# A two-layer convolution sequence on eight cores: the mode products of the first layer in two channel halves

## The chip, the cores and the metric

The kernel runs on the 8 cores of one Trainium2 chip. Each core makes two of the 16 images of the output and reads, beside its own two, the four images on either side, because the first layer smooths over the batch. The metric is the device time in microseconds of the slowest core; the smaller the better. A profile is one execution, taken on the slowest core of that execution.

## The reference

All in float32. x is (16, 64, 128, 128): images, channels, rows, columns.

```python
# layer 0: a spectral convolution on 20 x 20 modes, then a smoothing, then a column mask
x_ht = dht_2d(x)                                     # Hartley transform over rows and columns
out_ht[:, :, :20, :20] = compl_mul2d(x_ht[:, :, :20, :20], w1)   # per mode: 64 channels in, 64 out
y = dht_2d(out_ht) / (128 * 128)
y = gaussian_smoothing_4d(y)                         # radius 4, along images, channels, rows, columns
y = y * (abs(fftfreq(128)) <= 0.25)                  # mask over the columns
# layer 1: a residual block of 3x3 convolutions
o = bn(y, bn0); o = conv3x3(o, w1); o = prelu(bn(o, bn1))
o = bn(conv3x3(o, w2), bn2)
return prelu(o + y)
```

`compl_mul2d` adds, for each of the 400 modes, four channel products of x's mode or its mirrored mode with w1's mode or its mirrored mode.

## The kernel before

**Stages.** (1) *x stage.* x comes in 32 slices, two channels of ten images each, [128 rows x 2560] f32, 1.31 MB, through a ring of five slots. ScalarE rounds a slice to fp32r (`x_hi`), VectorE subtracts for the rest (`x_lo`), both in two halves of five images; TensorE then multiplies with the transform along one axis of the image, which has the batch smoothing in it (`fwd_split`, high part and low part): 20 products of `x_hi` (two per image) and 10 of `x_lo`, all summed in one bank [80 x 256]. ScalarE copies the bank out (`take_rows`), TensorE transposes it (`turn_rows`, one slice later), VectorE puts it into `tbuf`. (2) *Modes.* With all 64 channels in `tbuf`, the transform along the other axis: 20 modes by two functions, 40 f32 products of 128 weight columns (two images by 64 channels) and 92 moving columns, of which 21 are the answer. The 9 outer modes go to bank 5, the 11 inner ones to bank 6. ScalarE copies them to `hbuf`, VectorE and GpSimd form the sums and differences with mirrored modes (`sums_of_mirrored`) in `xx[0]` (outer) and `xx[1]` (inner). (3) *Mix.* 100 f32 products of the mode weights `wmix` (loaded through the ring behind x) with `xx`; the first 40 need `xx[0]`, the rest `xx[1]`. (4) *Channel smoothing, inverse transform, two convolutions*, pipelined over groups of rows on all engines until the stores of the output.

**What sets the order.** Every engine's program is written out by hand and runs in its own order; semaphores are the only ties. All loads stand in SP's queue in one order: the tables of the transform, x slice by slice (a slot is loaded again when `x_lo` of its slice is made), two norm tables, the table of mode functions `f2tab`, the mode weights, the convolution weights, constants. Slices 28 to 31 are loaded in halves (`HALVED = 4`, the last in three pieces), each with its own semaphore, so that a half can be converted when it has landed. Between x and the modes stand small products that are not used (`keep_busy`).

**The lines that the steps touch.** L1028 are the high products, L1034 the low ones, L1008 the transposes, L1016 the unused products, L1048 the modes, L1065 the mix. L521 makes `x_hi`, L778 `x_lo`, L510 copies rows, L768 writes `tbuf`. L530 to L535 copy the modes, L304 and L305 are the sums. L728 to L731 are variances and their reciprocal, L526 the root, L745 to L748 its refinement. L452 to L468 scale and split the convolution weights on GpSimd, L864 is the first thing on VectorE that waits for them.

Of the kernel before, what the change touches and what calls it, by code (L numbers as in the profile page):

```python
# [35 lines left out]
HALVED = 4  # L36
# [9 lines left out]
MODES_WIDE, MIX_WIDE = 92, 112  # L46
# [20 lines left out]
MODES_BANK = (5, 6)  # L67

# [54 lines left out]

def z_bank(b, n):
    return (Z_BANK if b else Z_BANK_FIRST)[n]


def conv_seq_kernel(nc, x, wmix, wconv, pcol, prow, fwd, f2tab, cblur, ytab, lift, rowfun, ident, out):
    with ExitStack() as ctx:
# [28 lines left out]
        f2_sb = sb("f2_sb", [128, 2 * KE * KE + MODES_WIDE], stack=first)  # L158
        prow_sb = sb("prow_sb", [128, 5, 128], stack=first)
# [3 lines left out]
        tbuf = sb("tbuf", [128, NF, B, C], stack=first)  # L163
# [44 lines left out]
        late_in = [[sem(f"late_in{n}_{h}") for h in range(len(LAST_PIECES))] for n in range(HALVED)]  # L208
# [7 lines left out]
        modes_out = sem("modes_out")  # L216
        zeroed = sem("zeroed")
        pool_sums = sem("pool_sums")
# [63 lines left out]
        def x_pieces(n):  # L282


            for h, (i0, i1) in enumerate(LAST_PIECES if n == NX - 1 else X_PIECES):
                landed = (late_in[n - NX + HALVED][h], 16) if n >= NX - HALVED else (x_in[n % XR], 16 * (n // XR + 1))
                yield slice(i0 * XW, i1 * XW), XS * n + h + 1, landed

# [57 lines left out]
        def _(sp):  # L346
            def load(n):

                src = x[n] if n < NX else wmix[:, (n - NX) * XL:(n - NX + 1) * XL]
                if n < NX - HALVED:  # L350
# [5 lines left out]
                for h, (i0, i1) in enumerate(LAST_PIECES if n == NX - 1 else X_PIECES):  # L356
                    part = slice(i0 * XW, i1 * XW)
                    if h < XS:

                        sp.wait_ge(x_lo_ready, XS * (n - XR) + h + 1 + (h > 0 and n - XR == NX - 1))  # L360
                    landed = late_in[n - NX + HALVED][h] if n < NX else w_in[n % XR][h]
# [36 lines left out]
        def _(pool):  # L398

            for cut in range(2):  # L400
                pool.memset(xx[cut][:, :], 0.0)
# [35 lines left out]

            for cut in range(2):

                pool.wait_ge(modes_out, cut + 1)  # L440
# [63 lines left out]
        def _(act):  # L504
# [10 lines left out]
            for n in range(NX):  # L515
# [13 lines left out]
            act.wait_ge(modes_full, 1)  # L529
            act.activation(hbuf[:, 0:OUTER, :], bank[:, MODES_BANK[0], 0:OUTER * KE].rearrange("p (i j) -> p i j", j=KE), ACT.Copy)  # L530
            act.activation(hbuf[:, K:KE, :], bank[:, MODES_BANK[0], 0:KE].rearrange("p (i j) -> p i j", j=KE), ACT.Copy)
            act.activation(hbuf[:, KE - OUTER:K, :], bank[:, MODES_BANK[0], OUTER * KE:(2 * OUTER - 1) * KE].rearrange(  # L532
                "p (i j) -> p i j", j=KE), ACT.Copy).then_inc(modes_out, 1)
            act.wait_ge(modes_full, 2)
            act.activation(hbuf[:, OUTER:KE - OUTER, :], bank[:, MODES_BANK[1], 0:(KE - 2 * OUTER) * KE].rearrange(  # L535
                "p (i j) -> p i j", j=KE), ACT.Copy).then_inc(modes_out, 1)
# [178 lines left out]
        def _(dve):  # L715
# [50 lines left out]
            def take_turned(n):  # L766
                dve.wait_ge(turned, n + 1)
                dve.tensor_copy(tbuf[:, :, :, n * XC:(n + 1) * XC].rearrange("p f b c -> p c b f"),  # L768
# [14 lines left out]
            variances()  # L783
# [3 lines left out]
            for cut in range(2):  # L787

                dve.wait_ge(modes_out, cut + 1)
# [3 lines left out]
                if cut == 0:  # L793
                    refine_root()
# [199 lines left out]
        def _(pe):  # L994

            pe.wait_ge(fwd_hi_ready, 1)
            pe.wait_ge(fwd_lo_ready, 1)
            pe.wait_ge(ident_in, 16)  # L1000

            def turn_rows(n):

                pe.wait_ge(rows_ready, n + 1)
                if n >= 2:
# [11 lines left out]

            for n in range(NX):
                if n >= 2:
# [3 lines left out]
                starts = {part.start // XW: pieces for part, pieces, _ in x_pieces(n)}  # L1023
                for i in range(BI):
                    if i in starts:
                        pe.wait_ge(x_hi_ready, starts[i])
                    for t in range(2):
                        pe.matmul(full, fwd_split[:, t, i * NF:i * NF + BF], x_hi[:, n % 2, i * XW:(i + 1) * XW], start=i + t == 0, stop=False)  # L1028
                if n > 0:
                    turn_rows(n - 1)  # L1030
                for i in range(BI):
                    if i in starts:
                        pe.wait_ge(x_lo_ready, starts[i])
                    last = pe.matmul(full, fwd_split[:, 0, i * NF:i * NF + BF], x_lo[:, n % 2, i * XW:(i + 1) * XW], start=False, stop=i == BI - 1)  # L1034
# [7 lines left out]
            pe.wait_ge(f2_in, 16)  # L1042
            pe.wait_ge(rows_out, NX)
            for bk, modes in zip(MODES_BANK, (OUTER_MODES, INNER_MODES)):
# [377 lines left out]
```

## Time and profile before

| | |
|---|---|
| three runs, median | 337.62 us (337.57 to 337.77) |
| profiled execution | 337.15 us |
| its span, first to last instruction | 335.6 us (cores: 331.7 to 335.6) |
| TensorE busy | 291.9 us, 87% |
| VectorE / ScalarE / GpSimd busy | 240.2 / 210.8 / 101.8 us |
| HBM read, written | 50.87 MB, 8.39 MB |
| chain that ended last | PE 50%, DMA 22%, DVE 10%, issue 5%, ACT 5%, POOL 3% |

The chain is followed back from the last instruction, at each step to what released it. A queued transfer appears in it with all the time that it stood in the queue. Averages over the span say little here: until about 120 us the transfers set the pace, then TensorE does, and after 276 us several engines in turn.

### The profile page before, as it was taken

The page shows a single profiled execution, that of the slowest core. Times are in us where ns is not written, and L with a number is a line of the kernel's source. Part 1 is how long each engine was busy: PE and PEld are TensorE (multiplying, and loading weights), DVE is VectorE, ACT ScalarE, POOL GpSimd, SP SyncE. Part 2 cuts the span into 40 slices and gives each one's busy share as a digit, 9 for nine tenths or more (in the row PEclk, how much of TensorE's full clock was granted, in tenths as well). Part 3 has the DMA queues.
Part 4 walks back from the last instruction along what each step waited for, and adds up shares of the span by engine and source line. Part 5 has one row for each costly group of instructions (what it writes and reads, how often), then busy time and mean ns, then how long its engine had stood idle before and what let it go on. Part 6 is the DMA issues. An engine that isn't in the chain of part 4 may idle for free.

```text
span 335.6 us, 6885 instructions; the slowest of 8 cores (331.7 to 335.6 us)
## 1 busy us (share of the span) xinstructions
PE 291.9 (87%) x2329; PEld 282.3 (84%) x2329; DVE 240.2 (72%) x358; ACT 210.8 (63%) x314; POOL 101.8 (30%) x121
## 2 busy tenths in 40 slices
PE   0499999998998999999999999999999999966700
PEld 0499999997998999899998798999999999966700
DVE  0378889887886888656555448998886888998510
ACT  2476766775775778110125568798998999974610
POOL 8000000000000000022884038476565457772300
PEclk9999999999999999999999999999999999978965
DMA  6999999999999999997000000000000005950097
GB/s 165 331 326 335 341 331 334 342 331 347 340 336 340 332 339 313 338 325 239 4 2 2 1 0 2 2 0 4 2 0 2 0 2 141 223 142 0 20 282 201
DMA packets 9514, 59.70 MB, mean 178 GB/s; under 512 B 1292, under 2 KB 2056, under 8 KB 4872
## 3 DMA queue, kind: packets, MB, share of 16 engines
q1 hardware_dynamic: 9320, 58.21, 54.2%
q10 hardware_dynamic: 160, 1.05, 1.2%
q8 instruction: 20, 0.33, 0.4%
q14 instruction: 14, 0.11, 0.1%
HBM read 50.87 MB, written 8.39 MB: 177 GB/s over the span
## 4 chain that ended last, share of the span: by engine, by line
PE 50%; DMA 22%; DVE 10%; issue 5%; ACT 5%; POOL 3%; POOLq 0%; SPq 0%; DVEq 0%; ACTq 0%
DMA ring<-in_x_dram 22%; PE bank L1206 12%; PE bank L1028 7%; PE bank L1065 7%; PE bank L1147 7%; DVE x_lo L778 5%; PE bank L1183 3%; PE bank L1113 3%; PE bank L1034 3%; PE bank L1048 3%; PE bank L1242 3%; ACT x_hi L521 2%; PE bank L1159 2%; DVE v_lo L890 1%; DVE mixed L815 1%
## 5 line engine op out<-in xcount | busy, mean ns | idle before, releaser
L778 DVE TENSOR_TENSOR x_lo<-ring,x_hi 128x1280 fp32r<-128x1280 f32 (+1 forms) x65 | 92.6, 1466 | 19.4 <-ACT x_hi L521 19.3
L521 ACT ACTIVATE x_hi<-ring 128x1280 fp32r<-128x1280 f32 (+1 forms) x65 | 78.3, 1249 | 38.7 <-DMA ring<-in_x_dram 38.7
L1028 PE MATMUL bank<-x_hi,fwd_split 128*80 128x256 f32 x640 | 82.9, 285 | 17.4 <-ACT x_hi L521 17.3
L1028 PEld LDWEIGHTS bank<-x_hi,fwd_split 128*80 128x80 f32 x640 | 77.4, 151 | 19.7 <-issue 19.5
L1206 PE MATMUL bank<-v_hi,w_hi 128*128 128x256 f32 x144 | 43.5, 302 | 6.0 <-DVE v_lo L890 3.1
L304 POOL TENSOR_TENSOR xx<-hbuf 64x40 f32<-64x40 f32 (+1 forms) x8 | 2.7, 338 | 141.2 <-ACT hbuf L532 138.3
L1034 PE MATMUL bank<-x_lo,fwd_split 128*80 128x256 f32 x320 | 44.6, 286 | 0.0
L1206 PE MATMUL bank<-v_hi,w_lo 128*128 128x256 f32 x144 | 41.5, 288 | 0.0
L1206 PE MATMUL bank<-v_lo,w_hi 128*128 128x256 f32 x144 | 41.4, 288 | 0.0
L632 ACT ACTIVATE obuf<-y,coef 64x256 f32<-64x256 f32 (+2 forms) x51 | 35.8, 702 | 4.2 <-DVE y L919 3.7
L1034 PEld LDWEIGHTS bank<-x_lo,fwd_split 128*80 128x80 f32 x320 | 37.7, 150 | 0.0
L1206 PEld LDWEIGHTS bank<-v_hi,w_hi 128*128 128x128 f32 x144 | 28.3, 197 | 6.9 <-issue 6.5
L413 POOL TENSOR_TENSOR v_f<-act_f 128x512 f32<-128x512 f32 x18 | 21.0, 1167 | 25.5 <-DVE act_f L875 25.5
L1206 PEld LDWEIGHTS bank<-v_lo,w_hi 128*128 128x128 f32 x144 | 28.4, 197 | 0.3
L1206 PEld LDWEIGHTS bank<-v_hi,w_lo 128*128 128x128 f32 x144 | 28.3, 196 | 0.0
L425 POOL TENSOR_TENSOR pq<-m 128x256 f32<-128x256 f32 x18 | 15.9, 882 | 38.6 <-ACT m L660 34.4
L890 DVE TENSOR_TENSOR v_lo<-v_f,v_hi 128x1024 fp32r<-128x1024 f32 x18 | 25.0, 1391 | 1.8 <-ACT v_hi L649 1.4
L875 DVE SCALAR_TENSOR_TENSOR act_f<-neg,coef,bank 128x512 f32<-128x512 f32 x18 | 13.4, 743 | 14.6 <-ACT neg L626 14.6
L1065 PE MATMUL bank<-xx,ring 128*128 128x112 f32 x200 | 22.5, 275 | 0.0
L1065 PEld LDWEIGHTS bank<-xx,ring 128*128 128x128 f32 x200 | 22.4, 192 | 0.0
L768 DVE COPY tbuf<-bank 128x160 f32<-128x160 f32 x32 | 14.5, 454 | 10.1 <-PE bank L1008 9.6
L649 ACT ACTIVATE v_hi<-v_f 128x1024 fp32r<-128x1024 f32 x18 | 19.1, 1062 | 2.3 <-PE bank L1242 1.6
(133 smaller groups left out, 504.8 us busy)
## 6 DMA issues: line engine op xcount, KB each, us to landing
ring<-in_x_dram SPq DMA_DIRECT2D x28, 1280.0 KB, 15.6
out_dram<-obuf SPq DMA_DIRECT2D x14, 512.0 KB, 5.8
ring<-in_wmix_dram SPq DMA_DIRECT2D x10, 640.0 KB, 18.2
ring<-in_x_dram SPq DMA_DIRECT2D x7, 640.0 KB, 14.4
out_dram<-obuf ACTq DMA_DIRECT2D x2, 512.0 KB, 10.1
w_f<-in_wconv_dram SPq DMA_DIRECT2D x1, 768.0 KB
f_sb<-in_f2tab_dram SPq DMA_DIRECT2D x1, 487.0 KB, 15.4
ring<-in_x_dram SPq DMA_DIRECT2D x1, 384.0 KB, 13.8
```

What stands on the lines that cost most here:

```text
L413: pool.tensor_tensor(v[:, :, 0:4:3, :], a[:, :, 0:N].rearrange("p e (h s) -> p e s h", s=2), a[:, :, 2:2 + N].rearrange("p e (h s) -> p e ...
L425: pool.tensor_tensor(pair_part(pq, ne, 0), m1, m2, ALU.add)
L521: act.activation(x_hi[:, n % 2, part], ring[:, n % XR, part], ACT.Copy).then_inc(x_hi_ready, 1)
L632: last = act.activation(dst, src, ACT.Copy, scale=sign)
L649: last = act.activation(v_hi[:, at:at + 4], v_f[:, (G * b + j) % AR], ACT.Copy)
L778: dve.tensor_tensor(x_lo[:, n % 2, part], ring[:, n % XR, part], x_hi[:, n % 2, part].bitcast(F32), ALU.subtract).then_inc(x_lo_ready, 1)
L890: last = dve.tensor_tensor(v_lo[:, at:at + 4], v_f[:, n % AR], v_hi[:, at:at + 4].bitcast(F32), ALU.subtract)
L1028: pe.matmul(full, fwd_split[:, t, i * NF:i * NF + BF], x_hi[:, n % 2, i * XW:(i + 1) * XW], start=i + t == 0, stop=False)
L1034: last = pe.matmul(full, fwd_split[:, 0, i * NF:i * NF + BF], x_lo[:, n % 2, i * XW:(i + 1) * XW], start=False, stop=i == BI - 1)
L1065: last = pe.matmul(flat[:, at:at + MIX_WIDE], ring[:, n % XR, m * 128:(m + 1) * 128], xx[cut][:, x_at:x_at + MIX_WIDE], start=True, stop=True)
L1147: last = pe.matmul(bank[:, z_bank(b, n), 0:12 * NP], w[:, 2 * kh + t, :], v[:, 12 * k + t:12 * k + t + 12, :], start=m == 0, stop=m == len ...
L1206: last = pe.matmul(dst, w[:, 2 * m + t, :], src, start=t == 0 and k == 0 and m == ms[0], stop=t == 1 and k == 2 and m == 2)
```

## The change

- **Modes in two channel halves.** `tbuf` is split into two parts of 32 channels. The first is complete after slice 15; its 40 products (64 weight columns, 48 moving ones) are spread over slices 18 to 27, two modes (four products) ahead of each slice's own. ScalarE copies them out in the course of slices 23 and 29. The second part's 40 products come after the last slice; image 0 of them is copied by ScalarE, image 1 by VectorE.
- **The mode functions** are no longer loaded as a table: six small factors are, after the fourth slice, and GpSimd builds the table.
- **x in pieces.** Slices 0 to 2 and 24 to 31 are loaded in pieces; the first slice stands ahead of the identity in SP's queue, in pieces of 3 and 7 images.
- **Order within a slice.** TensorE takes a piece's high products, then its low ones, then the next piece. The transposes of the slice before stand behind the first piece's high products.
- **Nine products on zeros** ahead of the first slice.
- **VectorE's variances** stand between the sums for `xx[0]` and those for `xx[1]`, the refinement of the root behind both; ScalarE's root stands behind the copies of the modes.

TensorE's program around the end of the x stage, before: the last slice (L1028, L1008, L1034), the unused products (L1016), the modes (L1048), the mix (L1065).

```order
L1028 MATMUL bank<-x_hi,fwd_split 80x256 x20
L1008 MATMUL bank<-ident_sb,rows_sb 128x80 x2
L1034 MATMUL bank<-x_lo,fwd_split 80x256 x10
L1016 MATMUL bank<-x_hi,fwd_split 80x512 x3
L1008 MATMUL bank<-ident_sb,rows_sb 128x80 x2
L1016 MATMUL bank<-x_hi,fwd_split 80x512 x3
L1048 MATMUL bank<-f_sb,tbuf 128x92 x40
L1065 MATMUL bank<-xx,ring 128x112 x100
```

All modes stand between the last slice and the mix. Now the same place on TensorE (L1115 high, L1120 low products, L1075 transposes, L1083 unused ones, L1093 modes, L1144 mix):

```order
L1115 MATMUL bank<-x_hi,fwd_split 80x256 x10
L1075 MATMUL bank<-ident_sb,rows_sb 128x80 x2
L1120 MATMUL bank<-x_lo,fwd_split 80x256 x5
L1115 MATMUL bank<-x_hi,fwd_split 80x256 x6
L1120 MATMUL bank<-x_lo,fwd_split 80x256 x3
L1115 MATMUL bank<-x_hi,fwd_split 80x256 x4
L1120 MATMUL bank<-x_lo,fwd_split 80x256 x2
L1083 MATMUL bank<-x_hi,fwd_split 80x512 x3
L1075 MATMUL bank<-ident_sb,rows_sb 128x80 x2
L1083 MATMUL bank<-x_hi,fwd_split 80x512 x3
L1093 MATMUL bank<-f_sb,tbuf 64x48 x40
L1144 MATMUL bank<-xx,ring 128x112 x100
```

The number of mode products at this place is the same, 40; each is half as wide on the weight side and about half on the moving side. And within the x stage, one of the ten slices from 18 to 27 on TensorE now:

```order
L1093 MATMUL bank<-f_sb,tbuf 64x48 x4
L1115 MATMUL bank<-x_hi,fwd_split 80x256 x10
L1075 MATMUL bank<-ident_sb,rows_sb 128x80 x2
L1120 MATMUL bank<-x_lo,fwd_split 80x256 x5
L1115 MATMUL bank<-x_hi,fwd_split 80x256 x10
L1120 MATMUL bank<-x_lo,fwd_split 80x256 x5
```

Four mode products are new in it; the slice's own 30 products and two transposes are as many as before. VectorE's program behind the last slice, before, from the variances to the first sums for `xx[1]`:

```order
L728 TENSOR_SCALAR var<-pcol_sb 128x1 x3
L730 TENSOR_SCALAR var<-prow_sb 128x128 x2
L731 RECIPROCAL inv<-var 128x259
L304 TENSOR_TENSOR xx<-hbuf 64x2x20
L305 TENSOR_TENSOR xx<-hbuf 64x2x20
```

and now, the same engine behind the last `tbuf` copy, with the copies of the modes (L847) that it did not have:

```order
L847 COPY hbuf<-bank 32x105
L847 COPY hbuf<-bank 32x21
L847 COPY hbuf<-bank 32x84
L339 TENSOR_TENSOR xx<-hbuf 64x2x20
L340 TENSOR_TENSOR xx<-hbuf 64x2x20
```

The variances now come after eight such sums, ahead of the copy and the sums for `xx[1]`.

The diff, cut to its core:

```diff
 LAST_PIECES = ((0, 5), (5, 8), (8, 10))
-HALVED = 4
+FIRST_PIECES = ((0, 3), (3, 10))
+FIRST_HALVED, HALVED = 3, 8
+WARM = 9
-MODES_WIDE, MIX_WIDE = 92, 112
+MODES_WIDE, MIX_WIDE = 48, 112
+CH = C // 2
+MODES_EARLY = {n: (2 * (n - 18), 2 * (n - 18) + 1) for n in range(18, 28)}
+EARLY_OUT = {23: 0, 29: 1}
...
+        def modes_pieces(b, part, cut):
+            rows, src = slice(b * C + part * CH, b * C + (part + 1) * CH), bank[b * CH:(b + 1) * CH, MODES_BANK[cut]]
+            runs = ((OUTER, KE - OUTER, 0),) if cut else ((0, OUTER, 0), (K, KE, 0), (KE - OUTER, K, OUTER))
+            for i0, i1, k0 in runs:
+                yield hbuf[rows, i0:i1, :], src[:, k0 * KE:(k0 + i1 - i0) * KE].rearrange("p (i j) -> p i j", j=KE)
...
             sp.dma_start(fwd_sb[:, :], fwd).then_inc(fwd_in, 16)
+            load(0)
             sp.dma_start(ident_sb[:, :], ident).then_inc(ident_in, 16)
-            for n in range(NX):
+            for n in range(1, NX):
                 load(n)
+                if n == FIRST_HALVED:
+                    sp.dma_start(f2_base[:, :, :], f2tab).then_inc(f2_in, 16)
...
-            sp.dma_start(f2_sb[:, :], f2tab).then_inc(f2_in, 16)
...
+                if n in EARLY_OUT:
+                    act.wait_ge(modes_full, EARLY_OUT[n] + 1)
+                    for b in range(B):
+                        for dst, src in modes_pieces(b, 0, EARLY_OUT[n]):
+                            last = act.activation(dst, src, ACT.Copy)
+                    last.then_inc(early_modes_out, 1)
             take_rows(NX - 1)
+            for cut in range(2):
+                act.wait_ge(modes_full, cut + 3)
+                for dst, src in modes_pieces(0, 1, cut):
+                    last = act.activation(dst, src, ACT.Copy)
+                last.then_inc(modes_out[0], 1)
             act.wait_ge(inv_ready, 1)
             act.activation(root[:, :], inv[:, :], ACT.Sqrt).then_inc(root_ready, 1)
...
-            variances()
             dve.wait_ge(zeroed, 1)
             for cut in range(2):
-                dve.wait_ge(modes_out, cut + 1)
+                dve.wait_ge(modes_full, cut + 3)
+                for dst, src in modes_pieces(1, 1, cut):
+                    last = dve.tensor_copy(dst, src)
+                last.then_inc(modes_out[1], 1)
...
                 for r in range(2):
                     last = sums_of_mirrored(dve, 1 - r, r, cut)
                 last.then_inc(dve_sums, 1)
                 if cut == 0:
-                    refine_root()
+                    variances()
+            refine_root()
...
+            pe.wait_ge(xx_zeroed, 1)
+            for _ in range(WARM):
+                pe.matmul(bank[0:BF, SPARE_BANK, 0:XW], xx[0][:, 0:BF], xx[0][:, 0:XW], start=True, stop=True)
...
+            def form_modes(part, ks):
+                for at_k in ks:
+                    cut = int(at_k >= len(OUTER_MODES))
+                    k = at_k - cut * len(OUTER_MODES)
+                    e = (OUTER_MODES, INNER_MODES)[cut][k]
+                    for f in range(2):
+                        at = (f * KE + e) * KE
+                        last = pe.matmul(bank[0:B * CH, MODES_BANK[cut], k * KE:k * KE + MODES_WIDE],
+                                         tbuf[:, f * K + e % K, part].rearrange("w b c -> w (b c)"),
+                                         f2_sb[:, at:at + MODES_WIDE], start=f == 0, stop=f == 1)
+                    if at_k in (len(OUTER_MODES) - 1, K - 1):
+                        last.then_inc(modes_full, 1)
             for n in range(NX):
+                if n in MODES_EARLY:
+                    if n == 18:
+                        pe.wait_ge(f2_made, 1)
+                        pe.wait_ge(rows_out, 16)
+                    form_modes(0, MODES_EARLY[n])
...
+                for part, pieces, _ in x_pieces(n):
+                    images = range(part.start // XW, part.stop // XW)
+                    pe.wait_ge(x_hi_ready, pieces)
+                    for i in images:
+                        for t in range(2):
+                            pe.matmul(full, fwd_split[:, t, i * NF:i * NF + BF], x_hi[:, n % 2, i * XW:(i + 1) * XW], start=i + t == 0, stop=False)
+                    if n > 0 and part.start == 0:
+                        turn_rows(n - 1)
+                    pe.wait_ge(x_lo_ready, pieces)
+                    for i in images:
+                        last = pe.matmul(full, fwd_split[:, 0, i * NF:i * NF + BF], x_lo[:, n % 2, i * XW:(i + 1) * XW], start=False, stop=i == BI - 1)
                 last.then_inc(x_used, 1)
...
             pe.wait_ge(rows_out, NX)
+            pe.wait_ge(early_modes_out, 2)
+            form_modes(1, range(K))
```

## Rows read from the trace of the kernel before

**Rows 1.** Windows: stretch, length, busy us by engine, clock, DMA share, GB/s.

```profile
80.00:120.00 40.00, 37.00 (x317) 36.36 (x318) 32.82 (x30) 27.71 (x31) 0.00 (x0) 1.00 1.00 339
141.20:150.20 9.00, 9.00 (x81) 9.00 (x82) 5.66 (x17) 0.89 (x4) 2.13 (x8) 1.00 0.98 332
```

**Rows 2.** Timeline of ScalarE, slices 12, 27, 31: start, us, operation, idle before.

```profile
58.91 2.44 ACT L521 ACTIVATE x_hi<-ring 128x1280 fp32r<-128x1280 f32 x2 [1.64 <-DMA ring<-in_x_dram]
...
119.36 2.44 ACT L521 ACTIVATE x_hi<-ring 128x1280 fp32r<-128x1280 f32 x2 [1.53 <-DMA ring<-in_x_dram]
...
132.44 2.70 ACT L521 ACTIVATE x_hi<-ring 128x1280 fp32r<-128x1280 f32 x3
```

**Rows 3.** Chain of waits: start, us, engine and line, records.

```profile
128.33 2.35 PE bank L1028 x20
130.68 0.14 PE bank L1008 x2
...
138.19 1.18 PE bank L1034 x10
...
141.19 9.12 PE bank L1048 x80
150.31 22.36 PE bank L1065 x200
...
177.97 5.00 PE bank L1113 x44
```

**Rows 4.** Timeline of TensorE, slices 18 and 23.

```profile
85.04 2.51 PE L1028 MATMUL bank<-x_hi,fwd_split 128*80 128x256 f32 x20
...
105.42 2.55 PE L1028 MATMUL bank<-x_hi,fwd_split 128*80 128x256 f32 x20 [1.22 <-ACT x_hi L521]
```

**Rows 5.** Groups by shape, TensorE's inverse transform: weights, out, count, busy, mean.

```profile
L1113 PE MATMUL bank<-ytab_sb,ring 128*128 128x136 f32 x36 | 6.6, 284 | 0.0
...
L1113 PE MATMUL bank<-ytab_sb,ring 128*128 128x68 f32 x16 | 2.8, 255 | 0.1
```

**Rows 6.** Timeline, all engines, from the first modes to their sums.

```profile
145.49 0.26 ACT L530 ACTIVATE hbuf<-bank 128x105 f32<-128x105 f32 x1 [0.86 <-PE bank L1048]
...
145.72 0.25 ACT L532 ACTIVATE hbuf<-bank 128x84 f32<-128x84 f32 x1
...
148.12 0.27 POOL L305 TENSOR_TENSOR xx<-hbuf 64x40 f32<-64x40 f32 x1
```

**Rows 7.** Timeline, VectorE and GpSimd, what is moved and what follows.

```profile
140.87 0.70 DVE L728 TENSOR_SCALAR var<-pcol_sb 128x1 f32<-128x1 f32 x3
...
142.34 1.78 DVE L731 RECIPROCAL inv<-var 128x259 f32<-128x259 f32 x1
...
153.08 0.38 POOL L305 TENSOR_TENSOR xx<-hbuf 64x60 f32<-64x60 f32 x1
...
175.79 2.35 POOL L468 TENSOR_TENSOR w_lo<-w_g,w_hi 128x1024 fp32r<-128x1024 f32 x1
...
184.58 0.77 DVE L864 TENSOR_TENSOR u_lo<-u,u_hi 128x588 fp32r<-128x588 f32 x1 [0.81 <-ACT u_hi L586]
```

**Rows 8.** TensorE after idle time: timeline, and the window's clock (third from right).

```profile
177.07 0.91 PE L1089 MATMUL bank<-cblur_sb,mixed 128*128 128x128 f32 x6 [0.82 <-DVE mixed L815]
...
296.69 0.36 PE L1206 MATMUL bank<-v_hi,w_hi 128*128 128x256 f32 x1 [2.96 <-POOL v_lo L491]
...
298.13 0.41 PE L1206 MATMUL bank<-v_hi,w_hi 128*128 128x256 f32 x1
298.35 0.41 PE L1206 MATMUL bank<-v_lo,w_hi 128*128 128x256 f32 x1
...
296.00:300.00 4.00, 3.31 (x18) 3.34 (x19) 3.92 (x6) 2.78 (x4) 3.52 (x6) 0.68 0.64 168
```

**Rows 9.** Windows, x in whole slices, then in halves: GB/s last.

```profile
110.00:120.00 10.00, 9.95 (x88) 9.73 (x86) 8.95 (x9) 6.33 (x9) 0.00 (x0) 1.00 0.99 334
125.00:130.00 5.00, 5.00 (x46) 5.00 (x44) 4.49 (x5) 4.25 (x5) 0.00 (x0) 1.00 0.98 319
```

More of the change, by code:

```diff
@@ L119, with pieces_of, in_pieces, whole_until @@
 BUSY_ROWS, BUSY_TURNED, BUSY_SMOOTHED = 3, 3, 5
+def pieces_of(n):
+    return FIRST_PIECES if n == 0 else LAST_PIECES if n == NX - 1 else X_PIECES
+def in_pieces(n):
+    return n < FIRST_HALVED or NX - HALVED <= n < NX
+def whole_until(n):
+    return sum(not in_pieces(m) for m in range(n % XR, n + 1, XR))
 def z_bank(b, n):
@@ L158, in conv_seq_kernel @@
         f2_sb = sb("f2_sb", [128, 2 * KE * KE + MODES_WIDE], stack=first)
+        f2_base = sb("f2_base", [128, 6, KE], stack=first)
+        f2_part = sb("f2_part", [128, 2, KE, KE], stack=first)
         prow_sb = sb("prow_sb", [128, 5, 128], stack=first)
@@ L162, in conv_seq_kernel @@
         var, inv, root = (sb(n, [128, 3 + 2 * 128], stack=first) for n in ("var", "inv", "root"))
-        tbuf = sb("tbuf", [128, NF, B, C], stack=first)
+        tbuf = sb("tbuf", [128, NF, 2, B, CH], stack=first)
         hbuf = sb("hbuf", [128, KE, KE], stack=first)
@@ L207, in conv_seq_kernel @@
         x_in = [sem(f"x_in{s}") for s in range(XR)]
-        late_in = [[sem(f"late_in{n}_{h}") for h in range(len(LAST_PIECES))] for n in range(HALVED)]
+        piece_in = {n: [sem(f"piece_in{n}_{h}") for h in range(len(pieces_of(n)))] for n in range(NX) if in_pieces(n)}
         w_in = [[sem(f"w_in{s}_{h}") for h in range(XS)] for s in range(XR)]
@@ L215, in conv_seq_kernel @@
         modes_full = sem("modes_full")
-        modes_out = sem("modes_out")
+        modes_out = [sem(f"modes_out_{e}") for e in ("act", "dve")]
+        early_modes_out = sem("early_modes_out")
+        f2_made = sem("f2_made")
         zeroed = sem("zeroed")
+        xx_zeroed = sem("xx_zeroed")
         pool_sums = sem("pool_sums")
@@ L349, in load @@
                 src = x[n] if n < NX else wmix[:, (n - NX) * XL:(n - NX + 1) * XL]
-                if n < NX - HALVED:
+                if n < NX and not in_pieces(n):
                     if n >= XR:
@@ L398, in _ @@
         def _(pool):
-            for cut in range(2):
-                pool.memset(xx[cut][:, :], 0.0)
+            pool.memset(xx[0][:, :], 0.0).then_inc(xx_zeroed, 1)
+            pool.memset(xx[1][:, :], 0.0)
             pool.memset(u[:, :, :], 0.0)
@@ L1022, in _ @@
                 full = bank[0:BF, n % 2, 0:XW]
[L1023 to L1034, printed above, removed]
+                for part, pieces, _ in x_pieces(n):
[9 more added lines that the diff above has]
+                        last = pe.matmul(full, fwd_split[:, 0, i * NF:i * NF + BF], x_lo[:, n % 2, i * XW:(i + 1) * XW], start=False, stop=i == BI - 1)
                 last.then_inc(x_used, 1)
@@ L1038, in _ @@
             keep_busy(BUSY_TURNED)
-            pe.wait_ge(f2_in, 16)
             pe.wait_ge(rows_out, NX)
-            for bk, modes in zip(MODES_BANK, (OUTER_MODES, INNER_MODES)):
-                for k, e in enumerate(modes):
-                    for f in range(2):
-                        at = (f * KE + e) * KE
-                        last = pe.matmul(bank[:, bk, k * KE:k * KE + MODES_WIDE],
-                                         tbuf[:, f * K + e % K, :, :].rearrange("w b c -> w (b c)"),
-                                         f2_sb[:, at:at + MODES_WIDE], start=f == 0, stop=f == 1)
-                last.then_inc(modes_full, 1)
+            pe.wait_ge(early_modes_out, 2)
+            form_modes(1, range(K))
             for i in range(KH):
@@ L1367, in tables @@
     smoothed = smoothed.reshape(N, (BI + B - 1) * NF)
-    f2 = np.pad(f2.reshape(N, 2 * KE * KE), ((0, 0), (0, MODES_WIDE)))
     cb = np.kron(np.eye(2), cb)
```

48 lines of the change are left out of this document (29 added, 19 removed).

## The prediction

> **What bounds the kernel now.** I read the windows by stage first, then the timeline of ScalarE (when a slice of x has landed), TensorE's own timeline, the chain of waits around the end of the x stage, and the timelines of VectorE and GpSimd between that stage and the mix. Up to about 120 us the DMA engines are full (share 1.00, 334 to 339 GB/s) while TensorE has gaps: 37.00 busy of 40 us [rows 1]. Whole slices of x land every 4.03 us: counted back from slice 31, the only one in three pieces, ScalarE's conversion of slice 12 starts at 58.91 and that of slice 27 at 119.36, 60.45 us for 15 [rows 2]. A slice costs TensorE less, 3.68 us: 2.35 for 20 high products, 0.14 for two transposes, 1.18 for 10 low ones [rows 3]. So TensorE waits now and then, as for 1.22 us before slice 23 [rows 4]. From slice 27 it never waits again: the x stage ends at 139.36, behind its last low products [rows 3]. After 1.83 us of the last transposes and unused products, the modes fill 141.19 to 150.31, and the mix starts at 150.31 without a gap [rows 3]. From there the chain runs mostly on TensorE, then through the tail's engines, each step released by work before it; what the mix's start gains or loses, the end gains or loses.
>
> **The change, part by part.**
>
> *Early modes (half the channels).* Each of slices 18 to 27 gets 4 products more, 40 in all, with 64 weight columns and 48 moving ones instead of 128 and 92. One of these f32 products is two records in the trace. Before, a record takes 114 ns (9.12 us by 80), in the mix 112 (22.36 by 200), and in the inverse transform 114 (5.00 by 44) although its moving side runs from 68 to 136 columns [rows 3, 5]. What these share is 128 weight columns, not the moving width, so I read about 112 ns as the price of the weight load. No row has an f32 record with 64 columns. Upper end: nothing is gained, 112 ns. Lower end: the moving side alone; a transpose with 80 columns takes 70 ns [rows 3], so 48 at that rate are 42. A gain below that is excluded, since the 48 columns must still stream. I take 60: half of 112, and a little for what does not shrink; 120 ns a product.
> The page "TensorE: Matmul & The Clock Gate" of the Trainium skill (LDWEIGHTS) puts a weight load at its column count over 1.2 GHz, 107 ns for 128 columns, near the row's 112; by it 64 columns are 53 ns, and the sum below would be a gain of 2.6 us. The same page of the Trainium skill (Wait — 56ns, not 53.3ns?) speaks against so much: with hardware decoding off, the sequencer spends about 62 ns on each matmul, however small; by that the gain would be 1.5 us.
>
> *The end of the x stage.* Slice 18 starts at 85.04 [rows 4]. The 14 slices from there take 14 x 3.68 = 51.52 us of TensorE, and the stage ends 54.32 us later, so 2.80 us are waiting. 40 early products cost 4.80. They use up the 2.80, and the stage becomes TensorE-bound: 85.04 + 51.52 + 4.80 = 141.36, 2.00 later. So finer pieces on the last 8 slices (halves, where 4 had them) buy nothing here: data are there before TensorE is. Taking a piece's low products before the next piece's high ones changes no count; it makes the transposes wait for ScalarE, which copies the rows only after both pieces (2.44 us for the pair [rows 2]), at most some 0.4 us where TensorE is not behind; since it is behind from slice 18 on, nothing.
>
> *The front.* The first slice in pieces and nine products on zeros start TensorE earlier and on the full clock. Worth nothing at the end: a row of the DMA-bound stretch still has TensorE waiting at slice 23 [rows 4]. If the first transfers moved earlier, at most the 0.4 us of one issue is gained; I take 0.
>
> *The last modes.* 40 products stand where 80 records of 114 ns were. The mix needs its first operand: the first 18 products, then evacuation and sums. Before, the first part's 36 records end at 141.19 + 4.10 = 145.29, and GpSimd's last sum ends at 148.39 [rows 6]: 3.10, with 0.1 for the wait 3.2. This was covered by the second part's products. Now it is not: VectorE copies half of the part beside ScalarE, in about the 0.48 us that ScalarE's three copies take [rows 6], so 3.2 stays. Mix after 18 x 0.120 + 3.2 = 5.36 us instead of 9.12: 3.76 saved. TensorE would be through its 40 products at 4.80, 0.56 before.
>
> *What moves past.* VectorE now runs the variances (3.2 us with the 1.78 of the reciprocal [rows 7]) between the two parts' sums, and the root's refinement behind both. The second operand is due 8.9 us after the mix's start (80 of 200 records). From the first part's end its sums take 3.2, the variances 3.2, and copy and sums about 3.2 (GpSimd's second sums end at 153.46 [rows 7], 3.15 after the modes), 9.6 in all, and the mix is 3.2 + 8.9 = 12.1 from there: hidden. If that cover went, each us would be a us of the mix. ScalarE's root waits for the variances ahead of its first copy of the mix, 2 us early. On GpSimd the table of modes is built from small factors, eight operations on 441 columns in the DMA-bound stretch; nothing waits for it before slice 18. Its weight split starts with the last constants and ends at 178.14, while VectorE needs it at 184.58 [rows 7]: a gain up to 6 us stays free. SP loads the table no more; its factors, 128 rows of 126 numbers or 64 KB, go out behind the fourth slice and put the x transfers back by 0.2 us at 339 GB/s [rows 1], which TensorE, behind as it is, does not see; the mix's weights come earlier.
>
> **Sum.** +2.00 - 3.76 = -1.76 us on the profiled execution, 337.15 (span 335.6, 1.55 around it): 335.39. The median of the runs shown is 337.62, 0.47 above; the same difference gives 335.9. With the bounds for a record: 42 ns gives +0.56 and -4.41, 333.8; 112 ns gives +6.16 and -0.16, 343.6. The sum is zero at 58 x p = 8.72, p = 150 ns a product, 75 ns a record.
>
> **Rivals.**
> - *The small products cost too much.* Place: slices 18 to 27. From 75 ns a record the change loses. At 90 ns: stage end +4.40, mix after 7.2 us (-1.92), 340.1; at 112 ns 343.6. For it: no row shows 64 columns, and a transpose still takes 70. Against it: the floor is the same for 68, 92, 112 and 136 moving columns.
> - *The clock falls in the new gap ahead of the mix.* After an idle 2.96 us TensorE's products soon come 0.22 us apart where 256 columns otherwise take 0.118 [rows 3], and the granted clock of 296 to 300 is 0.68, part of it at the 1.2 GHz level: some 15 products, 1.5 us lost [rows 8]. Against it: 0.82 us idle at 177.07 cost nothing of the kind, and the gap that I expect is 0.56. Time 337.4, no change.
> - *The early products fit into waits.* If slices land more evenly or earlier, the stage ends where it did: -3.76, 333.9. For it: landings are uneven, and 37.00 of 40 us leaves 3 us per ten slices; against it: 4.80 are wanted.
> - *Smaller transfers are slower.* 125 to 130 us, when halves were on the way, had 319 GB/s, 110 to 120, with whole slices, 334 [rows 9]: 5%, over four more halved slices 0.8 us. Time 336.7. Against it: the mix's weights, in pieces of the same size, moved at 332 [rows 1].
> The Trainium skill's page "DMA: Bandwidth & Descriptors" (Bandwidth, Measured) speaks for this rival, asking for transfers of at least 1 MiB; the halves of 640 KB are below that, and the weights' 332 GB/s [rows 1] bears it out little.
>
> **How the numbers follow.** Forecast 0.50, its own range 334.9 to 336.9; costly products 0.17; clock 0.12; waits filled 0.13; slower transfers 0.08. What a measurement of this kernel can tell from no change is about 0.2%, 0.68 us: faster is below 336.9, slower above 338.3. Faster: 0.45 of the forecast, 0.13, and half of the transfers, 0.62. Same: 0.05 of the forecast, 0.10 of the clock, 0.04, 0.19. Slower: 0.17 and 0.02, 0.19. The range, 333.7 to 339.0, leaves out the dear end of the first rival and the best end of the third.
>
> **What would show it.** Right: records of the mode products near 60 ns; no waits of TensorE from slice 18; the x stage's last low product near 141.4; the mix 5.4 us behind the first late mode, released by a sum on GpSimd; the clock at 1.00 in the mix. Wrong: a record over 75 ns, TensorE waiting for ScalarE between slices 18 and 31 (then the stage ends earlier than said), the mix waiting for its second operand, or products of 0.2 us in it.

## The result, and the profile after

The change made the kernel slower. Its median is 340.19 us beside 337.57 us (337.00 to 337.77) for the kernel before on the same chip, a ratio of 1.0081 with a 95% interval of 1.0066 to 1.0097. One of its five executions took 357.69 us, with the cores of one die at a lower granted clock than the others, and is left out of the ratio; the other four took 339.77 to 340.25. The prediction was 335.9 us, with a range of 333.7 to 339.0: wrong in sign, and the time is outside the range. The profiled execution took 340.25 us (span 338.6, core 5), against 337.15 (span 335.6, also core 5).

Where the 3.0 us of span come from is read by comparing the start of each stage on TensorE, in its own timeline:

| start on TensorE, us | before | after | later by | of it new in this stage |
|---|---|---|---|---|
| end of the x stage (last low product done) | 139.36 | 144.41 | 5.05 | +5.05 |
| last modes | 141.17 | 146.32 | 5.15 | +0.10 |
| mix | 150.15 | 151.83 | 1.68 | -3.47 |
| inverse transform | 177.81 | 180.33 | 2.52 | +0.84 |
| first convolution | 185.50 | 188.29 | 2.79 | +0.27 |
| span | 335.6 | 338.6 | 3.0 | +0.2 |

Two lines of TensorE's timeline of the kernel before, the mix and the inverse transform (start, busy us, engine, line, operation, tiles, records):

```profile
150.15 22.51 PE L1065 MATMUL bank<-xx,ring 128*128 128x112 f32 x200
...
177.81 5.15 PE L1113 MATMUL bank<-ytab_sb,ring 128*128 128x136 f32 x44
```

And TensorE's timeline of the kernel after, from the last low products (L1120) over the late modes (L1093), the mix (L1144) and the smoothing (L1168) to the inverse transform (L1192) and the first convolution (L1226):

```profile
144.02 0.40 PE L1120 MATMUL bank<-x_lo,fwd_split 128*80 128x256 f32 x2
...
146.32 4.84 PE L1093 MATMUL bank<-f_sb,tbuf 128*64 128x48 f32 x80
151.83 22.55 PE L1144 MATMUL bank<-xx,ring 128*128 128x112 f32 x200 [0.67 <-POOL xx L340]
175.99 4.50 PE L1168 MATMUL bank<-cblur_sb,mixed 128*128 128x128 f32 x38 [1.61 <-DVE mixed L878]
180.33 5.15 PE L1192 MATMUL bank<-ytab_sb,ring 128*128 128x136 f32 x44
...
188.29 0.46 PE L1226 MATMUL bank<-u_hi,w_hi 128*128 128x504 f32 x1 [1.02 <-DVE u_lo L927]
```

The late modes did what was predicted: 80 records in 4.84 us, 60 ns each, and the mix 5.51 us behind the first of them, released by a sum on GpSimd. The loss has two places. One is the x stage, which ends 5.05 us later where 2.00 were expected. The other is the wait of 1.61 us for VectorE's `mixed`, which stands ahead of the whole smoothing. Before, a wait of 0.82 us for `mixed` stood ahead of its last six products [rows 8].

**The x stage.** TensorE's timeline of the kernel after, from the end of slice 17 to the early modes ahead of slice 19, and a change from low to high products without a group between them (L1115 high, L1120 low products, L1075 transposes, L1093 early modes):

```profile
84.71 0.75 PE L1120 MATMUL bank<-x_lo,fwd_split 128*80 128x256 f32 x5
85.39 0.67 PE L1093 MATMUL bank<-f_sb,tbuf 128*64 128x48 f32 x8
85.98 1.40 PE L1115 MATMUL bank<-x_hi,fwd_split 128*80 128x256 f32 x10
87.22 0.30 PE L1075 MATMUL bank<-ident_sb,rows_sb 80*128 80x80 f32 x2
87.32 0.79 PE L1120 MATMUL bank<-x_lo,fwd_split 128*80 128x256 f32 x5
87.95 1.34 PE L1115 MATMUL bank<-x_hi,fwd_split 128*80 128x256 f32 x10
89.13 0.75 PE L1120 MATMUL bank<-x_lo,fwd_split 128*80 128x256 f32 x5
89.81 0.67 PE L1093 MATMUL bank<-f_sb,tbuf 128*64 128x48 f32 x8
...
140.00 0.75 PE L1120 MATMUL bank<-x_lo,fwd_split 128*80 128x256 f32 x5
140.59 1.34 PE L1115 MATMUL bank<-x_hi,fwd_split 128*80 128x256 f32 x10
```

From one early group to the next pass 89.81 - 85.39 = 4.42 us; a slice without one takes 3.68 [rows 3]. A group therefore costs 0.74 us, where its 8 records of 60 ns would be 0.48. The rest is around its edges. Five low products take 0.59 us from start to start ahead of high ones (140.00 to 140.59) but 0.68 ahead of a group (84.71 to 85.39); the group takes 0.59 or 0.60 where 8 records of 60 ns are 0.48; and the ten high products behind it take 1.24 (85.98 to 87.22) instead of 1.18 (87.95 to 89.13). No wait is in it: from slice 18 on TensorE waits for no other engine. Ten groups of 0.74 to 0.75 are 7.45 us. From the first early product to the last low one pass 59.0 us on each of the eight cores, where the prediction had 141.36 - 85.04 = 56.32; the cores differ only in when this stretch begins.

**VectorE and GpSimd.** What makes `mixed` late is seen in two timelines of the kernel after. GpSimd starts on the convolution weights as soon as VectorE has the signs (L795):

```profile
160.24 0.46 POOL L505 TENSOR_TENSOR prow_sb<-prow_sb,root 128x128 f32<-128x128 f32 x1 [2.73 <-DVE prow_sb L795]
160.84 1.82 POOL L507 TENSOR_TENSOR w_f<-w_f,prow_sb 128x768 f32<-128x768 f32 x1
163.14 0.82 POOL L520 CAST w_hi<-w_f 128x768 fp32r<-128x768 f32 x1 [0.48 <-POOL w_f L507]
164.11 1.82 POOL L521 TENSOR_TENSOR w_lo<-w_f,w_hi 128x768 fp32r<-128x768 f32 x1
```

VectorE is then at the coefficients (L810 to L821), operations on a few columns, and reaches its first sum for the smoothing (L878) at 166.01:

```profile
160.27 0.45 DVE L810 TENSOR_TENSOR coef<-root,pcol_sb 128x3 f32<-128x3 f32 x1 [0.17 <-DVE prow_sb L795]
...
161.09 1.59 DVE L812 TENSOR_TENSOR coef<-pcol_sb,coef 128x3 f32<-128x3 f32 x1
...
163.19 0.80 DVE L818 TENSOR_SCALAR u<-u,coef 128x2 f32<-128x2 f32 x1 [0.18 <-DVE coef L814]
...
164.16 1.80 DVE L819 TENSOR_SCALAR yr<-yr,coef 128x2 f32<-128x2 f32 x1
...
166.01 2.14 DVE L878 TENSOR_TENSOR mixed<-bank,diff 64x4 f32<-64x4 f32 x11
```

Three operations on 2 or 3 columns take 1.59, 0.80 and 1.80 us. Their ends, 162.68, 163.99 and 165.96, are those of the GpSimd operations beside them, 162.66, 163.96 and 165.93. A fourth, L810, takes 0.45 and ends with GpSimd's L505. In the kernel before VectorE was through with the coefficients at 155.6, ahead of GpSimd's start at 160.05, and these four took 0.16 to 0.23 us each.

### The profile page after: what moved, and what is told of

It reads as the page before. It is cut to its first block, busy times and chain, and to the rows that moved or that the text cites. A ratio compares the mean times of both kernels' runs of the same rounds, so it can differ in the third digit from the quotient of the medians.

```text
span 338.6 us, 7132 instructions; the slowest of 8 cores (336.4 to 338.6 us)
## 1 busy us (share of the span) xinstructions
PE 300.1 (89%) x2427; PEld 284.2 (84%) x2427; DVE 248.9 (73%) x362; ACT 213.2 (63%) x322; POOL 116.0 (34%) x130
## 3 DMA queue, kind: packets, MB, share of 16 engines
q10 hardware_dynamic: 160, 1.05, 1.2%
## 4 chain that ended last, share of the span: by engine, by line
PE 50%; DMA 16%; DVE 13%; ACT 7%; issue 6%; POOL 2%; DVEq 0%; SPq 0%; POOLq 0%; ACTq 0%
DMA ring<-in_x_dram 16%; PE bank L1115 11%; PE bank L1285 10%; PE bank L1226 7%; PE bank L1120 5%; PE bank L1262 3%; DVE x_lo L835 3%; PE bank L1192 3%; DVE mixed L878 3%; PE bank L1093 2%; ACT x_hi L574 2%; PE bank L1321 2%; PE bank L1238 2%; PE bank L1168 1%; ACT obuf L689 1%
## 5 line engine op out<-in xcount | busy, mean ns | idle before, releaser
L835 DVE TENSOR_TENSOR x_lo<-ring,x_hi 128x1280 fp32r<-128x1280 f32 (+2 forms) x65 | 97.6, 1541 | 15.4 <-ACT x_hi L574 15.3
L574 ACT ACTIVATE x_hi<-ring 128x1280 fp32r<-128x1280 f32 (+2 forms) x65 | 78.3, 1249 | 19.7 <-DMA ring<-in_x_dram 19.5
L1115 PE MATMUL bank<-x_hi,fwd_split 128*80 128x256 f32 x640 | 86.9, 281 | 3.3 <-ACT x_hi L574 3.3
L1115 PEld LDWEIGHTS bank<-x_hi,fwd_split 128*80 128x80 f32 x640 | 76.8, 148 | 4.6 <-issue 4.0
L1120 PE MATMUL bank<-x_lo,fwd_split 128*80 128x256 f32 x320 | 49.6, 284 | 1.9 <-DVE x_lo L835 1.8
L1120 PEld LDWEIGHTS bank<-x_lo,fwd_split 128*80 128x80 f32 x320 | 38.0, 148 | 3.3 <-issue 3.2
L563 ACT ACTIVATE rows_sb<-bank 80x256 f32<-80x256 f32 x32 | 12.0, 376 | 29.5 <-PE bank L1120 29.4
L1144 PE MATMUL bank<-xx,ring 128*128 128x112 f32 x200 | 22.6, 275 | 0.7 <-POOL xx L340 0.7
L1144 PEld LDWEIGHTS bank<-xx,ring 128*128 128x128 f32 x200 | 22.4, 192 | 0.8 <-issue 0.8
```

The costliest lines, as they stand in the source:

```text
L574: act.activation(x_hi[:, n % 2, part], ring[:, n % XR, part], ACT.Copy).then_inc(x_hi_ready, 1)
L835: dve.tensor_tensor(x_lo[:, n % 2, part], ring[:, n % XR, part], x_hi[:, n % 2, part].bitcast(F32), ALU.subtract).then_inc(x_lo_ready, 1)
L1144: last = pe.matmul(flat[:, at:at + MIX_WIDE], ring[:, n % XR, m * 128:(m + 1) * 128], xx[cut][:, x_at:x_at + MIX_WIDE], start=True, stop=True)
```

## The experiments

My theory after the profile: (a) in the x stage each change between the fp32r products of x and a small f32 group costs some 0.25 us, which ten groups pay ten times; (b) the variances, moved behind the first sums, push VectorE's coefficients into GpSimd's weights, where they stand still, and `mixed` is late. Rivals: the smaller transfers or the new order of products cost time of themselves; small records are dearer in the x stage however they are grouped; the wait ahead of the smoothing has another cause.

**1. All but the modes.** The kernel before with the front, the pieces and the product order of the change:

```diff
-HALVED = 4
+FIRST_PIECES = ((0, 3), (3, 10))
+FIRST_HALVED, HALVED = 3, 8
+WARM = 9
...
+                for part, pieces, _ in x_pieces(n):
+                    images = range(part.start // XW, part.stop // XW)
+                    pe.wait_ge(x_hi_ready, pieces)
...
+                    pe.wait_ge(x_lo_ready, pieces)
```

> The changed kernel's front, its pieces (halves on the last 8 slices, the first slices in pieces) and its order of high and low products, with the modes of the kernel before: 40 products of 128 by 92 behind the x stage, the ready-made table loaded again, VectorE's and ScalarE's order of before. Theory (the early products and VectorE's order carry the whole loss): the x stage ends at 139.2 to 139.8 us, the mix starts at 150.2 to 150.8, time 337.6 +- 0.4. Rival (pieces and order of products cost something of themselves, through smaller transfers or waits for ScalarE): the x stage ends at 140.5 or later, time 338.7 or more.

Measured: 337.03 us, ratio to before 0.9989 (0.9975 to 1.0003). TensorE's timeline (L1056 low products, L1070 modes, L1087 mix):

```profile
138.24 0.40 PE L1056 MATMUL bank<-x_lo,fwd_split 128*80 128x256 f32 x2
...
140.44 9.14 PE L1070 MATMUL bank<-f_sb,tbuf 128*128 128x92 f32 x80
149.42 22.51 PE L1087 MATMUL bank<-xx,ring 128*128 128x112 f32 x200
```

The stage ends by 138.6, somewhat earlier than either theory said, and the median lies 0.2 us below the range of the theory. That is no gain yet: on the eight cores it ends between 137.3 and 139.3, and between 137.0 and 139.4 before. So neither smaller transfers nor the order of products is part of the loss, and what they gain, if anything, is too small to tell here. The modes and what moved with them carry all of it.

**2. One block.** The changed kernel, its 40 early products together ahead of slice 18:

```diff
-MODES_EARLY = {n: (2 * (n - 18), 2 * (n - 18) + 1) for n in range(18, 28)}
-EARLY_OUT = {23: 0, 29: 1}
+MODES_EARLY = {18: tuple(range(K))}
+EARLY_OUT = {20: 0, 21: 1}
```

> The changed kernel with all 40 early products in one block ahead of slice 18 instead of 4 ahead of each of slices 18 to 27. Theory (a record is 62 ns wherever it stands; the excess is paid at each change between the wide products of x and the small ones, some 0.25 us a group): the excess of ten groups, 7.45 - 5.0 = 2.45 us, shrinks to one group's 0.25; the x stage ends near 142.2, the mix starts 7.4 us later at 149.6, the time falls by about 2.2 us to 338.0. Rival (small records are dearer while transfers and conversions run beside them, 93 ns wherever they stand): the block takes 7.4 us, the stage ends at 144.4, time 340.2 as before this edit.

Measured: 336.40 us, ratio 0.9976 (0.9965 to 0.9988): faster than the kernel before. The timelines of TensorE's weight loads (PEld) and of its products:

```profile
85.37 4.74 PEld L1093 LDWEIGHTS bank<-f_sb,tbuf 128*64 128x64 f32 x80 [0.17 <-issue]
90.17 1.16 PEld L1115 LDWEIGHTS bank<-x_hi,fwd_split 128*80 128x80 f32 x10
...
141.43 0.40 PE L1120 MATMUL bank<-x_lo,fwd_split 128*80 128x256 f32 x2
...
149.15 22.55 PE L1144 MATMUL bank<-xx,ring 128*128 128x112 f32 x200 [0.58 <-POOL xx L340]
...
176.12 0.91 PE L1168 MATMUL bank<-cblur_sb,mixed 128*128 128x128 f32 x6 [0.82 <-DVE mixed L878]
```

The same 80 records take 4.80 us from the first load to the next product's, 60 ns each, beside the same transfers and conversions. The rival, dear records, falls. The stage ends at 141.8, 2.6 before that of the kernel after. The gain in time is larger than the 2.2 us expected, 1.0081 - 0.9976 = 1.05% or 3.5 us, because the wait of 1.61 us went too and only the old 0.82 is left. GpSimd's and VectorE's timelines show why:

```profile
159.47 0.45 POOL L505 TENSOR_TENSOR prow_sb<-prow_sb,root 128x128 f32<-128x128 f32 x1 [4.53 <-DMA rowfun_sb<-in_rowfun_dram]
```
```profile
158.23 0.16 DVE L812 TENSOR_TENSOR coef<-pcol_sb,coef 128x3 f32<-128x3 f32 x1
...
159.46 0.06 DVE L821 MEMSET coef<- 128x1 f32 x1
```

The whole stretch is earlier: the coefficients end at 159.5, just as the last constants land and let GpSimd go.

**3. GpSimd's weights later.** The changed kernel with one wait:

```diff
             pool.wait_ge(signs_ready, 2)
+            pool.wait_ge(coef_ready, 1)
             for l in range(2):
                 split_weights(l)
```

> The changed kernel with one wait added: GpSimd starts to split the convolution weights only when VectorE has the coefficients. Nothing else moves. Theory (three small operations of VectorE on SBUF alone, 1.59, 0.80 and 1.80 us, each end with the GpSimd operation beside them, so they stand still for GpSimd; TensorE's wait of 1.61 us ahead of the smoothing is made of that): the coefficients take 0.15 to 0.25 us apiece, done near 162.1 instead of 165.9, the mirrored sums start there, the wait ahead of the smoothing goes, and the time falls by 1.3 to 1.6 us to 338.6 to 338.9; GpSimd's weights come 2 us later, unseen. Rival (VectorE's later order alone makes the wait, or the operations are slow of themselves): the operations stay near 1.6 to 1.8 us, time 340.2 or, with GpSimd later, more.

Measured: 339.34 us, ratio 1.0069 (1.0050 to 1.0089). The timelines of VectorE (L813 is what L812 was), GpSimd and TensorE:

```profile
159.11 0.16 DVE L813 TENSOR_TENSOR coef<-pcol_sb,coef 128x3 f32<-128x3 f32 x1
...
160.34 0.06 DVE L822 MEMSET coef<- 128x1 f32 x1
```
```profile
160.56 0.46 POOL L505 TENSOR_TENSOR prow_sb<-prow_sb,root 128x128 f32<-128x128 f32 x1 [4.74 <-DVE coef L822]
```
```profile
177.00 0.91 PE L1169 MATMUL bank<-cblur_sb,mixed 128*128 128x128 f32 x6 [0.82 <-DVE mixed L879]
```

No operation stands still any more, and on all eight cores only the old 0.82 us are left. In the kernel after, seven cores wait 1.61 to 1.67 us; the eighth, core 2, whose mix began at 149.88, does not, and its last six products wait 0.72. That answers what the wait is worth. I had expected 1.3 to 1.6, but the new wait replaces the old one, so 1.61 - 0.82 = 0.79 is all there is to win. The two medians lie 0.85 apart, the two ratios 0.12% or 0.4 us; the medians are not from the same set of runs, and the intervals of the ratios overlap, so the time by itself proves little, and the timelines decide. From the mix to the inverse transform pass 27.70 us here (150.04 to 177.74), 28.50 in the kernel after and 27.66 before.

**4. VectorE's order.** The changed kernel with the variances in VectorE's idle time, the root between ScalarE's two groups of copies:

```diff
+            variances()
             take_turned(NX - 1)
+            reciprocals()
...
                 if cut == 0:
-                    variances()
-            refine_root()
+                    refine_root()
```

> The changed kernel with VectorE's order changed: variances ahead of the last copy of turned rows and the reciprocal behind it, both in idle time of VectorE; ScalarE's root between its two groups of mode copies; the root's refinement between the two groups of sums. Theory (the variances between the sums delay the coefficients into GpSimd's weights): coefficients done before 159, mirrored sums at each part of the mix as it comes, no wait ahead of the smoothing, mix start unchanged near 151.8; time 338.6 to 338.9, as with the later weights. Rival (the wait ahead of the smoothing has another cause, so the order is worth nothing): 340.2. Rival (the last copy of turned rows or the first mode copies come late behind the moved work): the mix starts after 152.3, 339.3 or more.

Measured: 339.05 us, ratio 1.0055 (1.0036 to 1.0073). Timelines of VectorE (L882 are the sums for the smoothing) and TensorE:

```profile
157.02 0.16 DVE L815 TENSOR_TENSOR coef<-pcol_sb,coef 128x3 f32<-128x3 f32 x1
...
158.60 4.90 DVE L882 TENSOR_TENSOR mixed<-bank,diff 64x4 f32<-64x4 f32 x24
```
```profile
145.67 4.84 PE L1097 MATMUL bank<-f_sb,tbuf 128*64 128x48 f32 x80
151.18 22.56 PE L1148 MATMUL bank<-xx,ring 128*128 128x112 f32 x200 [0.67 <-POOL xx L340]
...
178.13 0.91 PE L1172 MATMUL bank<-cblur_sb,mixed 128*128 128x128 f32 x6 [0.81 <-DVE mixed L882]
```

The coefficients are done by 158.5, the long wait is gone, and the mix starts 5.51 us behind the late modes as before, so nothing was delayed. The median is a little above the 338.6 to 338.9 that I gave, for the reason found in experiment 3: the old 0.81 us stay. The order of VectorE's work is one sufficient cure for the second loss; the times do not tell it from that of experiment 3.

**5. Twenty groups.** The changed kernel with one early mode (4 records) ahead of each half of slices 18 to 27:

```diff
-                    form_modes(0, MODES_EARLY[n])
+                    form_modes(0, MODES_EARLY[n][:1])
...
+                    if n in MODES_EARLY and part.start > 0:
+                        form_modes(0, MODES_EARLY[n][1:])
                     pe.wait_ge(x_hi_ready, pieces)
```

> The changed kernel with the 40 early products in twenty groups of 2 (4 records) instead of ten of 4: one ahead of each half of slices 18 to 27. The products stay the same. Theory (each group costs some 0.25 us beside its records of 60 ns): ten groups more cost 2.5 us; a slice takes 3.68 + 2 x (0.24 + 0.25) = 4.66 us instead of 4.43, the x stage ends near 146.9, time 342.5 to 343. Rival (a small record costs 93 ns in the x stage whatever the grouping, and one block is cheap for another reason): slices stay at 4.43, time 340.2.

Measured: 343.15 us, ratio 1.0164 (1.0127 to 1.0201). TensorE's timeline, one slice:

```profile
95.56 1.41 PE L1117 MATMUL bank<-x_hi,fwd_split 128*80 128x256 f32 x10
...
97.63 0.43 PE L1093 MATMUL bank<-f_sb,tbuf 128*64 128x48 f32 x4
97.99 1.41 PE L1117 MATMUL bank<-x_hi,fwd_split 128*80 128x256 f32 x10
...
100.27 1.41 PE L1117 MATMUL bank<-x_hi,fwd_split 128*80 128x256 f32 x10
...
147.34 0.40 PE L1122 MATMUL bank<-x_lo,fwd_split 128*80 128x256 f32 x2
```

A slice takes 100.27 - 95.56 = 4.71 us: 3.68, 0.48 for 8 records, and 0.55 for two groups' edges, 0.275 each. The stage ends near 147.7 and the time is 343.15, both a little beyond what I expected, as the edges are a little dearer than 0.25. Counted from the first early product to the last low one, so that the arrival of x plays no part, one, ten and twenty groups of the same products take 56.5, 59.0 and 61.9 us, on all eight cores within 0.1 us of that.

**6. Both cures.** One block, and VectorE's order of experiment 4.

> The changed kernel with both edits at once: the 40 early products in one block, and VectorE's order of the run with the moved variances. Theory (the wait ahead of the smoothing came only because the x stage ended late; with the block it is gone already): the order adds nothing, time as with the block alone, 336.4 +- 0.4. Rival (VectorE's order is worth its 0.3 per cent whatever the stage does): 335.3 to 335.6.

Measured: 337.11 us, ratio 0.9977 (0.9953 to 1.0001). The ratio is that of the block alone; the median is 0.3 us above the range that I gave. Either way VectorE's order adds nothing that can be told once the stage ends early, and all eight cores have the old wait of 0.80 to 0.82 us. The two losses do not add up as separate terms: in these runs the second appears only where the stage ends late.

**7 and 8. The group by itself.** The one-block kernel with unused work ahead of slices 19 to 28. In run 7 it is f32:

```diff
+                if 19 <= n < 29:
+                    for _ in range(4):
+                        pe.matmul(bank[0:B * CH, SPARE_BANK, 0:MODES_WIDE], tbuf[:, 0, 0].rearrange("w b c -> w (b c)"),
+                                  f2_sb[:, 0:MODES_WIDE], start=True, stop=True)
```

> The one-block kernel with unused work added: 4 f32 products (8 records, 64 weight columns, 48 moving) into an unused part of PSUM ahead of each of slices 19 to 28, the same small groups as in the changed kernel, with nothing that evacuates them. Theory (the group itself costs 0.745 us): slices 19 to 28 take 4.42 us each, the x stage ends 7.4 later than with one block alone. Rival (the excess came with the modes' own evacuation or data): 3.68 + 0.48 = 4.16 a slice.

In run 8 it is `for _ in range(8)` with `fwd_split[:, 0, 0:B * CH]` and `fwd_split[:, 1, 0:MODES_WIDE]`, fp32r like the products of x.

> As the run with small f32 groups, but the 8 records of each added group are fp32r products (64 weight columns, 48 moving), the format of the x products around them. Theory (the excess is the change between the formats, f32 and fp32r): no load waits at the group's edges; a slice takes 3.68 plus 8 records of 27 to 62 ns, 3.9 to 4.18 us, and the following ten products keep their length. Rival (the excess is that of any group of small products between wide ones): 0.25 us beside the records again, 4.15 to 4.43 a slice, with the same waits at the edges.

TensorE's timeline of the run with f32 groups, the first high products of two slices:

```profile
95.15 1.41 PE L1119 MATMUL bank<-x_hi,fwd_split 128*80 128x256 f32 x10
...
99.58 1.40 PE L1119 MATMUL bank<-x_hi,fwd_split 128*80 128x256 f32 x10
```

and of the run with fp32r groups (L1108 is the added group):

```profile
94.42 1.38 PE L1119 MATMUL bank<-x_hi,fwd_split 128*80 128x256 f32 x10
...
98.14 0.59 PE L1108 MATMUL bank<-fwd_split 128*64 128x48 f32 x8
98.57 1.38 PE L1119 MATMUL bank<-x_hi,fwd_split 128*80 128x256 f32 x10
```

One execution of each took 345.61 and 343.56 us. A slice with an f32 group takes 4.43 us, as in the changed kernel, though nothing evacuates it: the copies of the modes are no part of the excess. With fp32r it takes 4.15, which is 3.68 and 8 records of 59 ns, with nothing left for edges. From the first early product to the last low one the two runs take 63.98 and 61.25 us: over the 56.45 of one block, ten f32 groups add 7.53, where I had expected 7.4, and ten fp32r groups 4.80, their records alone. So the 0.27 us come with f32 products between fp32r ones, not with small products between wide ones. The two runs also differ in the tiles that they read, but the tiles of the f32 group cost 60 ns a record in the long block. An f32 product is two records here and an fp32r one is one; whether the edge comes from the number format itself or from that is not separated. In the f32 runs the first weight load of a group stands 0.17 us apart from the load before it (the PEld line of experiment 2), which the fp32r groups do not show; what TensorE does in that time no view tells.

## Why the prediction was wrong, step by step

- *Price of a record.* The number was right: 60 ns was taken and 60 measured, in the late block (4.84 us by 80) as in the x stage (4.80 by 80 in one block). The reason given, half the weight columns, is not shown, and the number may owe something to luck: the moving side was halved as well, an fp32r record of this shape takes 59, and the transposes, which have 128 weight columns too, take 70 [rows 3].
- *The end of the x stage.* This step failed, in its term "40 early products cost 4.80". Ten groups cost 7.45 us: the term priced the records and left out what an f32 group costs at its edges between fp32r products, some 0.27 us each, 2.65 together. With the first group starting at 85.39 where slice 18 did at 85.04, 85.39 + 51.52 + 7.45 = 144.36, beside 144.41 measured. The rest of the step held: TensorE has no waits from slice 18 on, the 2.80 us of waits were used up, and one block takes 56.45 us where the sum had 56.32. The 2.80 were those of core 5, the latest of the eight before; the others waited 1.5 to 3.0 us there, and by the median of the cores the stage ends 6.05 us later (137.73 to 143.78), so the slowest core does not overstate the loss.
- *The front, halves and order of products.* Costed at nothing; experiment 1 shows no loss, and no gain that can be told. The transposes do wait for ScalarE there, 0.2 to 0.6 us now and then, where the prediction said at most 0.4; in the kernel after, TensorE is behind from slice 18 on, and no such wait is left.
- *The last modes.* Right in mechanism: 5.51 us from the late modes to the mix, 5.36 predicted. The saving is 3.47 us instead of 3.76, since the kernel before needed 8.98 us there (141.17 to 150.15); I had read 9.12 from the chain's piece [rows 3].
- *What moves past.* This step failed too. The second operand of the mix was on time, as said. But I followed the moved variances only as far as the mix's operands and stopped there. Behind them in VectorE's queue stood the coefficients and the sums for the smoothing. They came beside GpSimd's weights, stood still, and cost 1.61 - 0.82 = 0.79 us ahead of the inverse transform. "GpSimd's weight split starts with the last constants" was true before and in experiment 2 (its L505 is released by a transfer there), but in the kernel after VectorE's signs came later still.
- *The sum.* +0.10 and +5.05 for +2.00, -3.47 for -3.76, +0.84 for nothing, and 0.5 us downstream that the prediction did not have. Of that, 0.27 is ScalarE's gap of 0.33 us in which nothing that the profile shows is waited for, ahead of a copy of the inverse transform, where the kernel before has 0.05; it is there in experiments 2 and 4 (0.32 and 0.33), not in experiment 1 (0.04). Its cause was not tested.
- *The rivals.* "The small products cost too much" had the right place, slices 18 to 27, and at 90 ns nearly the right time, 340.1, but by a dearer record, which the one block excludes. The clock stayed at 1.00 through the mix. The waits held 2.80 us, less than the early products took. Slower transfers are excluded by experiment 1.

## What to carry to other kernels

When small products of another format are slipped between products on TensorE, price the edges of each group as well as the records, and bundle them: with the same 80 records the kernel lost 0.8% in ten groups and gained 0.2% in one. When work is moved on an engine that is idle on average, follow its queue past the next consumer to all that stands behind, and look at what the neighbouring engine does at the new time. A wait that appears is worth its length less that of the wait it replaces.

## What the runs showed of the hardware

- A group of f32 products between fp32r ones costs 0.27 us beside its records (63.98 against 61.25 us for a stretch with ten such groups and with ten of fp32r, experiments 7 and 8); a group of 8 fp32r records there costs 59 to 60 ns a record and nothing more. With 64 weight columns an f32 and an fp32r record cost the same, 60 and 59 ns, where an f32 one with 128, and a wider moving side, costs 112 [rows 3].
- Operations of VectorE on 2 or 3 columns take 0.15 to 0.23 us alone, and up to 1.80 us beside GpSimd, ending within 0.03 us of GpSimd's operation. The sums for the smoothing, which read one operand from PSUM, go on at 0.2 us beside GpSimd's work on the weights (2.14 us by 11 at 166.01). The Trainium skill's page "SBUF — State Buffer" (Who interferes with whom) has as a rule that a VectorE instruction with two inputs in SBUF contends with a GpSimd instruction that reads SBUF, and that this contention is an exclusive lock. The traces here agree for the operations with two inputs, L810 (0.45 us) and L812 (1.59 us). L818 and L819, which take one tensor and a column of scalars, stood still as well, 0.80 and 1.80 us. Experiments 2 and 3 show that keeping the two engines apart in time removes it; in experiment 4 one operation (L821, 157.95) still meets GpSimd's L505 and takes its 0.46 us.
